# Order of VectorE's and ScalarE's work in the Q stage of a linear-attention and mixture-of-experts layer

## What was changed

In the inner loop of the Q stage VectorE adds the bias of tile `v` and multiplies the first piece of Q before it normalizes tile `v - 1`, and the choice of experts (`p_last`) moves from behind the second product with Q to between the two. ScalarE makes the first reciprocal before the deviation of tile `v - 1`, and the exponential of the score comes after the second Q piece. The same operations are done as before.

```diff
@@ vector_program
                     if (ch, m) != (0, 0):
                         p_first(v - 1)
-                        norm2(v - 1)
+                    add_bias(v)
+                    q_mul(i - 1)
                     if b + 1 < B and (ch, m) == (NCH - 2, TPC - 1):
                         evac1((b + 1) * NT)
-                    q_mul(i - 1)
-                    add_bias(v)
+                    if (ch, m) != (0, 0):
+                        norm2(v - 1)
+                        p_last(v - 1)
                     q_mul(i)
-                    if (ch, m) != (0, 0):
-                        p_last(v - 1)
             q_mul(b * 32 + 31)
@@ scalar_program
                     q_tile(i)
+                    recip(i - 1)
                     if (ch, m) != (0, 0):
                         rstd2(v - 1)
-                    recip(i - 1)
+                    q_tile(i + 1)
                     if (ch, m) != (0, 0) and v % 4 == 0 and v >= 8:
                         score((v - 8) // 4)
-                    q_tile(i + 1)
                     recip(i)
                     if v > 0:
                         evac2(v - 1)
```

## The program it belongs to

```python
def attn(x, W_qkv, W_proj, b_proj):          # 16 heads of 64, DIM 1024
    qkv = (x @ W_qkv.T).reshape(B, N, 3, h, d).transpose(2, 0, 3, 1, 4)
    q, k, v = (qkv[0], qkv[1], qkv[2])
    q = jnp.exp(-0.5 * jnp.square(q))
    k = jnp.exp(-0.5 * jnp.square(k))
    kv = jnp.einsum('bhnd,bhne->bhde', k, v)
    k_sum = k.sum(axis=2)
    z = 1.0 / (jnp.einsum('bhnd,bhd->bhn', q, k_sum) + 1e-06)
    out = jnp.einsum('bhnd,bhde,bhn->bhne', q, kv, z)
    return out.transpose(0, 2, 1, 3).reshape(B, N, C) @ W_proj.T + b_proj

def ffn(x, gate_w, gate_b, expert_w, expert_b):   # 8 experts, the top 2 of each row
    logits = jnp.einsum('bsd,ed->bse', x, gate_w) + gate_b
    topv, topi = jax.lax.top_k(logits, K)
    keep = jax.nn.one_hot(topi, E).sum(axis=-2)
    gate_score = jax.nn.softmax(jnp.where(keep > 0, logits, -jnp.inf), axis=-1)
    expert_out = jnp.einsum('bsd,edo->bseo', x, expert_w) + expert_b
    return jnp.einsum('bseo,bse->bso', expert_out, gate_score)

x = x + attn(layernorm(x), ...)                   # x is 32 x 2048 x 1024, f32
x = x + ffn(layernorm(x), ...)
```

## The kernel as it stood

| what | before |
|---|---|
| median of the runs | 1868.45 us (lowest 1867.7) |
| profiled execution, own time | 1870.51 us |
| its span, slowest core | 1868.6 us (cores 1844.3 to 1868.6) |
| PE busy | 1660.1 us, 89% |
| DVE busy | 1098.5 us, 59% |
| ACT busy | 733.9 us, 39% |
| POOL busy | 538.0 us, 29% |
| chain that ended last | PE 66%, issue 9%, DMA 8%, DVE 7%, ACT 6% |
| granted clock of the slowest core | 0.955 |

### Its profile

One profiled execution on the slowest core, in us unless ns is written; L12 is line 12 of the kernel. 1 busy time (PEld: TensorE's weight loads), 2 busy tenths in 40 slices (PEclk: granted clock), 3 DMA queues, 4 the chain that ended last, 5 costly groups with the idle time before them and its releaser, 6 DMA issues.

```text
span 1868.6 us, 35009 instructions; the slowest of 8 cores (1844.3 to 1868.6 us)
## 1 busy us (share of the span) xinstructions
PE 1660.1 (89%) x10343; PEld 801.8 (43%) x10343; DVE 1098.5 (59%) x2007; ACT 733.9 (39%) x1263; POOL 538.0 (29%) x454
## 2 busy tenths in 40 slices
PE   5999989999889999889999887329999999998997
PEld 2444435444434544344444443104444444444543
DVE  5556778656778655678755666324555545554553
ACT  3235754336664335565335654112222222222221
POOL 0000001100121100212000122335666666665664
PEclk9999999999999999999999988659999999999998
DMA  9994446871856871666524999928999999999998
GB/s 285 191 161 64 153 130 159 138 138 41 140 129 145 142 152 41 114 138 150 115 74 141 188 158 165 123 21 153 184 190 191 184 184 173 187 183 176 188 189 135
DMA packets 102684, 276.29 MB, mean 148 GB/s; under 512 B 16270, under 2 KB 32926, under 8 KB 102480
## 3 DMA queue, kind: packets, MB, share of 16 engines
q0 software_dynamic: 56560, 129.33, 42.0%
q1 hardware_dynamic: 41152, 127.04, 30.0%
q10 hardware_dynamic: 4800, 17.69, 3.8%
HBM read 173.76 MB, written 142.88 MB: 169 GB/s over the span
## 4 chain that ended last, share of the span: by engine, by line
PE 66%; issue 9%; DMA 8%; DVE 7%; ACT 6%; POOL 1%; another core or an unknown queue 1%; DVEq 0%; ACTq 0%; SPq 0%; POOLq 0%
PE pk L452 24%; PE pk L712 21%; PE pk L476 7%; PE pk L518 6%; DMA xg<-ln2s,idxt 5%; DMA x<-x 3%; PE pk L693 3%; ACT r L1162 2%; PE pk L441 2%; ACT sq L1141 1%; PE pk L464 1%; DVE x L832 1%; ACT r L1164 1%; DVE st L737 1%; POOL out L398 1%
## 5 line engine op out<-in xcount | busy, mean ns | idle before, releaser
L712 PE MATMUL pk<-wall,xT 128*128 x2272 | 519.5, 381 | 7.4 <-ACT xT L1281 6.3
L452 PE MATMUL pk<-wkv,lnx 128*128 128x512 bf16 x2048 | 467.7, 381 | 11.0 <-DVE wkv L755 6.6
L1105 DVE SCALAR_TENSOR_TENSOR z<-pk,scr,z 128x512 f32<-128x512 f32 x284 | 213.1, 750 | 272.7 <-PE pk L712 245.1
L323 POOL DMA_INDIRECT tab<-ent,ridx x128 | 132.9, 1038 | 804.7 <-DVE x L825 506.4
L1281 ACT COPY xT<-pk 128x1024 bf16<-128x1024 bf16 x142 | 143.7, 1012 | 467.7 <-PE pk L693 313.8
L712 PEld LDWEIGHTS pk<-wall,xT 128*128 128x128 bf16 x2272 | 216.7, 98 | 247.5 <-issue 49.3
L452 PEld LDWEIGHTS pk<-wkv,lnx 128*128 128x128 bf16 x2048 | 191.7, 98 | 227.6 <-issue 18.0
L1141 ACT ACTIVATE sq<-pk 128x512 f32<-128x512 f32 x256 | 151.8, 593 | 335.9 <-PE pk L452 239.2
L398 POOL DMA_INDIRECT out<-z,idxt x142 | 225.9, 1591 | 184.6 <-DVE z L1105 118.9
L518 PE MATMUL pk<-mt,q 128*128 128x512 bf16 x1024 | 239.4, 387 | 36.9 <-DVE x L832 20.1
L476 PE MATMUL pk<-lnx,wq 128*128 128x512 bf16 x1024 | 262.4, 404 | 0.0
(11 more groups left out here) (106 smaller groups left out, 1347.7 us busy)
## 6 DMA issues: line engine op xcount, KB each, us to landing
x<-x SPq DMA_DIRECT2D x128, 512.0 KB, 8.8
out<-x SPq DMA_DIRECT2D x64, 512.0 KB
scr_we<-ew POOLq DMA_DIRECT2D x32, 512.0 KB, 13.8
ln2s<-nrm SPq DMA_DIRECT2D x64, 256.0 KB
wall<-scr_we ACTq DMA_DIRECT2D x8, 2048.0 KB
stage<-wkvT SPq DMA_DIRECT2D x8, 1024.0 KB, 15.4
xg<-ln2s,idxt POOLq DMA_INDIRECT x142
out<-z,idxt POOLq DMA_INDIRECT x142
```

Of the source, the lines that this page charges most:

```text
L323: eng.indirect_dma_start(tab, bass.IndirectOffsetOnAxis(ap=ridx[c % 2][:, i:i + 1], axis=0), ent[c % 2][:, 2 * i:2 * i + 2], None).then_in ...
L452: inst = eng.matmul(bank, lnx[ch][:, dt * CH + m * 128:dt * CH + (m + 1) * 128], wkv[:, dt * 2 * D + fc * 512:dt * 2 * D + (fc + 1) * 512] ...
L712: inst = eng.matmul(pk[(j % 3) * 2 + oc], xT[j % 2][:, dt * 128:(dt + 1) * 128], wall[:, bass.ds(off + (oc * DT + dt) * 1024, 1024)].bitca ...
L1105: inst = eng.scalar_tensor_tensor(s, pk[(j % 3) * 2 + oc], scr[:, j:j + 1], s, op0=ALU.mult, op1=ALU.add)
```

## Measured

The kernel now needs 1.3% less time.

The changed kernel takes 0.9871 of the time before, with a 95% interval of 0.983 to 0.9912: 24 us less of 1868.5 us (16 to 32). It is faster, by 1.3%: less than the 2% that the forecast held likely at 0.80, and less than half of its 58 us. The ratio compares the fast executions of both kernels and leaves out those in which one core or one die was markedly slower. The spans of the profiled executions, 1868.6 and 1832.6 us, differ by 36 us, because the profiled one of the changed kernel was the fastest of all its runs; the ratio is the better measure.

What follows compares the result with a forecast made beforehand. TensorE, at 8.05 us per projection, was taken as the bound, with a ring of waits losing 77 us over four Q stages. Three quarters back, 58 us, takes 1868.5 to 1811 us; range 1794 to 1845.

Steps and rivals of the forecast that it cites:

- its 58 us: Q stages: three quarters of the estimated 77 us lost would come back, taking 1868.5 to 1811 us.
- a ring of waits: Q stage: choice delays residual, ScalarE waits for statistics (26.4 us in nine waits), reciprocal and product come late, TensorE waits 1.28 us.
- about 8 us a tile: Q stage: VectorE's need averaged over four tiles, just under TensorE's 8.05 us, so nearly full pace looked possible.
- the 77 us lost in all four stages: Q stages: loss against 8.05 us per projection, 11.3 us in the first, 21.9 in the third, second and fourth taken alike.
- DMA as busy in the fourth sequence only: Fourth sequence's Q stage: busy DMA was listed among the losses that stay; no separate size given.
- The fear that was named: Q stage: bias and first product push norm and transpose past TensorE's need, 0.5 us in each of 48 tiles, about 1880 us.

## Review

### Why the gain was less than half of the forecast

- **What bound the kernel there, right.** The forecast said that a ring of waits, and not any engine's work, held the Q stage: the choice of experts delays the residual, ScalarE waits for its statistics before it makes a reciprocal, and the product with it delays the next residual. In the changed kernel ScalarE's wait for the statistics fell from 26.4 to 0.5 us in the third sequence's stage, and where no load is late one projection follows another after 8.05 us. In the first sequence twelve projections take 89.8 us instead of 99.8, where eleven such turns are 88.6. With ScalarE's half of the change alone the stretch is 92.8 us, with VectorE's alone 95.2: each breaks the ring, and together they reach TensorE's pace. VectorE had more room than the forecast gave it: it was put at about 8 us a tile, and in a stage that ran at 8.05 us a turn, with the entries written elsewhere, it was busy for 70.9 of 85 us, 6.7 us a tile.
- **The step that failed: three quarters of the 77 us lost in all four stages would come back, 58 us.** The Q stages lost 75 us before (mean over the cores) and still lose 44 after; 31 us came back there, and 24 us of the time. The forecast looked for what the new order does to the engines and left out what it does to the transfers. It named DMA as busy in the fourth sequence only; loads that land late are what limits the second and third too.
- **The main cause of the shortfall: the writes of the table entries make the loads of the residual land late.** The table has entries of 8 bytes, two DMAs of 128 of them for a tile. With these entries written in the K and V stages (and kept in six buffers for it, the rest as changed) the four stretches sum to 364.2 us instead of 398.2, 10 above TensorE's pace instead of 44: 90.9 us in the second sequence and 88.7 in the fourth. A load then landed 5.0 us after its issue (the median), where one in the changed kernel was waited for until 16.9 us after it. The median 4 KB packet took 159 ns in both; but with the writes in the stage 17% of the packets of loads and stores took over 500 ns, up to 4.6 us, without them 1%. The mean rose from 142 to 348 ns by that, and the DMA engines' share from 0.45 at 154 GB/s to 0.97 at 140 (means of the cores). In the first sequence, where hardly any entries are written, the changed kernel was 1.2 us above the pace. How the small writes hold some packets up isn't shown. The Trainium skill, "DMA: Bandwidth & Descriptors", section Specifications, puts the smallest transfer at line rate at 512 B, as below it a DMA engine reads, modifies and writes. The trace agrees that small writes are slow for their bytes: for the same packet time the table's queue moved less than a tenth of what the loads and stores did. They took only 2.3% of the engines' time, though, and whether that rule is why the other packets stand no run here shows.
- **What makes the kernel feel it: the bias moved ahead.** The slow packets were there before the change (of the 4 KB packets 3 to 23% took over 500 ns, by core, in the second sequence), and the kernel had the time for them. The load of a residual tile is issued behind a norm two turns earlier. Before, 16 to 22 us passed until the bias needed it; now the bias comes sooner in its turn and the turns are shorter, so 12 to 14 us pass in the first sequence, and beside table writes the tile is late: VectorE waits 66.2 us in 19 waits (13.2 us in one before), the first product with Q stands behind the bias, and TensorE waits for it. With VectorE's part alone the wait is 64.7 us, with ScalarE's alone 19.1 us. With the bias put behind the choice and the rest as changed, it is 22.5 us, and the kernel takes 0.9723 of the time before instead of 0.9871. (The first ratio is from another chip, on which the changed kernel itself wasn't run; its second and third stretches, in a run that differs from it only later, are 3 to 5 us shorter there, so how large this gain is stays unsure.) With the bias left ahead but the loads issued before the stores the ratio is 0.9758; the wait for loads is gone and 63.8 us of waiting for the stores of the norm come in its place.
- **Of the two parts, ScalarE's carries the measured gain.** Alone it takes 0.9855 of the time before, both together 0.9871, VectorE's alone 0.9906 (intervals of 0.3 to 0.6% to each side). VectorE's part adds 3 us to it in the first sequence (92.8 to 89.8 us) and nothing that shows in the others: the three later stretches sum to 304.8 us without it and 308.4 with it, where single cores of one execution differ by 4 to 12 us in a stretch.
- **The fear that was named, wrong.** That the norm, now behind bias and product, would come too late for the transpose and cost 0.5 us a tile, did not happen by itself: in the first sequence there is nothing of it. TensorE does wait 36.9 us for the norm over the span, 25.0 of it in the Q stages; there every such wait of over 1 us follows a wait of VectorE for a load, the longest, 13.28 us, one of 14.38 us.
- **The fourth sequence.** It gained least, 110.2 to 107.3 us. With the experts' weights loaded later it took 93.4 us, with the table entries written elsewhere and the weights as they were 88.7 us (the first on another chip, where the stages before it were 3 to 5 us shorter too). Neither stream alone makes it as slow as both do.

### What to carry to other kernels

When engines are made to keep a faster pace, work out what the transfers must then do: how long each load has from issue to use, in turns, and how long it takes to land beside whatever else the stage transfers. Here 20 us shrank to 12. DMA's busy share isn't the measure of reserve: at 0.94 to 1.00 seven of eight cores lost 2 to 4 us in a stretch once their loads had some 16 us, and at 0.92 to 1.03 with 12 us all lost 10 to 15. Tiny writes in a stage deserve suspicion, since their own time and bytes say little of what they do to other transfers. An operation that waits for a load belongs behind the work that others wait for. And a change made of several moves should be split before it is priced: the two halves gave 1.5% and 0.9% alone, and 1.3% together.

### What the hardware showed that was not expected

- Writes of 8-byte entries, 2.3% of the DMA engines' time by their own packets, made the packets of the other queue (3 KB on average) take 348 ns instead of 142 on the mean, with the median of the 4 KB packets unmoved at 159 ns: 17% of the packets stood for over 500 ns, against 1%. The number of bytes says nothing of it. Whether size, indirection or the place in DRAM does it wasn't tried.
- After a long wait the matmuls were slow for a while. In the fourth stage TensorE stood still for 13.28 us, and the eight matmuls of Q that followed took 3.57 us instead of 1.89:

```profile
1028.98 3.61 PE L518 MATMUL pk<-mt,q 128*128 128x512 bf16 x15
1045.88 1.01 PE L529 MATMUL pk<-cb_s,nrm 128*128 128x128 bf16 x8 [13.28 <-DVE nrm L843]
...
1046.94 3.57 PE L476 MATMUL pk<-lnx,wq 128*128 128x512 bf16 x8
```

  The windows view gives the granted clock there (the column behind POOL): 1.00 before the wait, 0.75 over the 15 us in which TensorE worked for only 2.54, and 0.50 in the stretch behind it, the lower of the two levels, 1.2 of 2.4 GHz.

```profile
1025.00:1029.00 4.00, 4.00 (x26) 1.74 (x24) 3.38 (x6) 2.82 (x4) 0.00 (x0) 1.00 0.97 196
1030.00:1045.00 15.00, 2.54 (x12) 0.98 (x10) 1.93 (x3) 2.54 (x5) 0.00 (x0) 0.75 0.94 88
1046.90:1050.30 3.40, 3.40 (x15) 1.20 (x13) 2.88 (x9) 1.01 (x1) 0.83 (x1) 0.50 1.19 247
```

- The cores drift apart where loads are late. The stretches of the kernel before differ by 1 to 2 us between cores in sequences one to three, and by 8.6 us in the fourth; those of the changed kernel differ by 1.3 us in the first, by 5 to 8 us in the second and third, and by 12 us in the fourth (101.9 to 114.2). With the entries written elsewhere they differ by 0.6 us in the second and 0.1 us in the fourth. The time is that of the slowest core, so the mean gain of the cores isn't reached.
